# The row of the key bias in PSUM, its constant on ScalarE, and a new order of scalings and roundings

## The edit

The products of the key bias read the row from PSUM: from `pv[1]` for the first batch, and from the upper half of the bank `mb` afterwards, into which a transpose of 32 x 32 blocks puts it anew for each batch (`u_row` itself now holds the transposed blocks). Four of the eight products go ahead of the maxima of half 1, one goes behind each of the last four maxima. ScalarE adds the constant `cqk`. The two splits of u go ahead of the maxima of half 1. The outputs of half 1 are scaled ahead of the subtraction of half 1's maximum. ScalarE rounds the last two chunks of half 1 between the g tiles. In the prologue GpSimd makes `wb`, and the products and the splits of g have another order.

```diff
+        u_everywhere = mb[:, C:2 * C]
+        u_first = pv[1][:, 0:C]
...
+            pool.wait_ge(wout_loaded, 16)
+            pool.wait_ge(bv_loaded, 16)
+            nc.gpsimd.tensor_tensor(wb[:], wout[:], bv_row[:].unsqueeze(1).broadcast_to([P, CB, C]),
+                                    ALU.mult).then_inc(wb_ready, 1)
...
+            def key_bias(b, par):
+                act.wait_ge(sk_step, KT * (b + 1))
+                nc.scalar.activation(sk[par][:], sk_sum[:], ACT.Identity, bias=cqk[:, 0:1]).then_inc(sk_ready, 1)
...
                     for th in range(HALVES):
                         round_tokens(b + 1, 1 - par, th)
+                    key_bias(b + 1, 1 - par)
                 for c in range(CHUNKS):
                     exp_chunk(h + 1, 1, c)
-                    if c > 0:
+                    if 0 < c < CHUNKS - 1 or (c > 0 and last):
                         round_p(h + 1, 1, c - 1)
...
                 if not last:
-                    round_p(h + 1, 1, CHUNKS - 1)
                     for t in range(GT):
                         round_g(b + 1, t)
+                        if t % 2 == 0:
+                            round_p(h + 1, 1, CHUNKS - 2 + t // 2)
...
+            def spread_u_row(b):
+
+                dve.wait_ge(sub_done, CHUNKS * (HALVES * b + 1))
+                nc.vector.transpose(u_everywhere, u_row[:]).then_inc(u_row_moved, 1)
+
-            def key_bias_step(b, kt, home=tok):
+            def key_bias_step(b, kt, home=tok, row=u_everywhere):
 
                 dve.wait_ge(tok_loaded, 16 * (b + 1))
+                if row is u_everywhere:
+                    dve.wait_ge(u_row_moved, b)
+                    dve.wait_ge(sk_ready, b)
                 wait(dve, sk_step, KT * b + kt)
                 nc.vector.scalar_tensor_tensor(
-                    out=products[:], in0=home[:, kt, :], scalar=1.0, in1=u_row[:],
+                    out=products[:], in0=home[:, kt, :], scalar=1.0, in1=row,
                     op0=ALU.mult, op1=ALU.mult, accum_out=sk_sum[:, kt:kt + 1]).then_inc(sk_step, 1)
-
-            def key_bias(b, par):
-                dve.wait_ge(sk_step, KT * (b + 1))
-                nc.vector.tensor_scalar(out=sk[par][:], in0=sk_sum[:], scalar1=cqk[:, 0:1], scalar2=None,
-                                        op0=ALU.add).then_inc(sk_ready, 1)
...
                 if not first:
                     denominators(h - 1)
+                if not last:
+                    spread_u_row(b)
+                if not first:
+                    if not last:
+                        for kt in range(KT // 2):
+                            key_bias_step(b + 1, kt)
+                    for cb in range(CB):
+                        split_u(h - 1, cb)
                 for kt in range(1, KT):
                     max_step_of(b, 1, kt)
-                    if not first and kt <= CB:
-                        split_u(h - 1, kt - 1)
-                    if not last and kt >= KT // 2:
-                        for n in range(2):
-                            key_bias_step(b + 1, 2 * (kt - KT // 2) + n)
-                if not last:
-                    key_bias(b + 1, 1 - par)
+                    if first:
+                        key_bias_step(b + 1, kt - 1)
+                        if kt == KT - 1:
+                            key_bias_step(b + 1, kt)
+                    elif not last and kt >= KT // 2:
+                        key_bias_step(b + 1, kt)
                 maximum_everywhere(h + 1)
-                for c in range(CHUNKS):
-                    subtract_max(h + 1, 1, c)
                 if not first:
                     for ob in range(CB):
                         scale_output(b - 1, 1, ob)
+                for c in range(CHUNKS):
+                    subtract_max(h + 1, 1, c)
```

More of the change, by code:

```diff
@@ L191, in attention_program @@
         sk_ready = sem("sk_ready")
+        u_row_moved = sem("u_row_moved")
         max_step = sem("max_step")
@@ L447, in _ @@
                     round_tokens(0, 0, t // 2, tok_first)
+            key_bias(0, 0)
             def batch(b, par, first=False, last=False):
@@ L670, in _ @@
             dve.wait_ge(u_row_full, 1)
-            nc.vector.tensor_copy(u_row[:], pv[1][:, 0:C]).then_inc(u_row_ready, 1)
+            nc.vector.transpose(u_row[:], u_first).then_inc(u_row_ready, 1)
             dve.wait_ge(w_cols_ready, 2)
-            dve.wait_ge(u_row_ready, 1)
-            for t in range(CB):
+            for t in range(GT):
                 split_g(0, t)
[L676 to L684, removed]
+                if t == CB - 1:
+                    for kt in range(KT // 2):
+                        key_bias_step(0, kt, tok_first, u_first)
+            for kt in range(KT // 2, KT):
+                key_bias_step(0, kt, tok_first, u_first)
             dve.wait_ge(wb_ready, 1)
@@ L955, in batch @@
                         pe.wait_ge(u_row_ready, 1)
+                        pe.wait_ge(sk_step, KT)
                         for c in range(CB):
```

## What the kernel has to compute

```python
qkv = jnp.einsum('oc,bchw->bohw', w_in, x) + b_in[None, :, None, None]
q, k, v = jnp.split(qkv, 3, axis=1)
scores = jnp.einsum('bchw,bcHW->bhwHW', q, k)
scores = scores.reshape(b, h, w, h * w) / math.sqrt(c)
attn = jax.nn.softmax(scores, axis=-1).reshape(b, h, w, h, w)
h = jnp.einsum('bhwHW,bcHW->bchw', attn, v)
out = jnp.einsum('oc,bchw->bohw', w_out, h) + b_out[None, :, None, None]
return out + x
```

## Where the time went without the edit

| what | before |
|---|---|
| time, median of 3 (lowest to highest) | 2108.69 us (2107.66 to 2108.82) |
| profiled execution, its span | 2109.21 us, 2107.4 us |
| TensorE busy (matmuls) | 1852.3 us, 88% |
| VectorE busy | 1761.2 us, 84% |
| GpSimd busy | 1607.0 us, 76% |
| ScalarE busy | 1160.0 us, 55% |
| TensorE waiting for the scaled outputs, for g_lo | 178.7 us, 68.7 us |
| first score tile of half 0 taken by ScalarE, two batches in a row | at 1001.19 and 1065.68 us |
| 48 matmuls of the scores of half 1 in a row | 10.88 us |

### Its profile

How to read it: one execution, slowest core, us unless ns; L and a number is a source line. 1 busy time by engine, 2 the same in 40 slices (tenths; PEclk the granted TensorE clock), 3 DMA queues, 4 the chain that set the end, 5 groups by cost and what they waited for, 6 DMA issues and landing times.

```text
span 2107.4 us, 27162 instructions
## 1 busy us (share of the span) xinstructions
PE 1852.3 (88%) x7732; PEld 1504.0 (71%) x7732; DVE 1761.2 (84%) x2987; ACT 1160.0 (55%) x1473; POOL 1607.0 (76%) x706
## 2 busy tenths in 40 slices
PE   8589988889888898888998888988889888899888
PEld 7467766677666687666776667766668766677667
DVE  6798888888888988889887888878898788987887
ACT  5455654555645646455565455565564655556544
POOL 2767977779777788777797777977778877778776
PEclk9799999999999999999999999999999999999999
DMA  3011110111110111101111011111011110111100
GB/s 108 10 51 51 60 60 26 44 50 60 60 54 17 60 50 60 60 10 60 50 60 60 22 49 50 60 60 44 27 60 50 60 60 10 60 50 60 60 20 30
DMA packets 69846, 102.89 MB, mean 49 GB/s; under 512 B 3328, under 2 KB 36480, under 8 KB 69760
## 3 DMA queue, kind: packets, MB, share of 16 engines
q1 hardware_dynamic: 68944, 101.85, 14.6%
q10 hardware_dynamic: 816, 0.27, 0.1%
HBM read 68.55 MB, written 33.55 MB: 48 GB/s over the span
## 4 chain that ended last, share of the span: by engine, by line
PE 55%; DVE 28%; issue 14%; ACT 2%; DVEq 1%; POOL 0%; ACTq 0%; POOLq 0%
PE ring L787 38%; PE pv L901 16%; DVE products L619 8%; DVE s L598 5%; DVE o L638 2%; DVE u_lo L630 1%; DVE den L583 1%; DVE g_lo L611 1%; DVE mb L546 1%; DVE m L540 1%; DVE mx_t L526 1%; DVE mb L528 1%; ACT s L414 1%; DVE mb L554 1%; DVE dsum_t L552 1%
## 5 line engine op out<-in xcount | busy, mean ns | idle before, releaser
L296 POOL TENSOR_TENSOR e_lo<-s,e_hi 128x1024 fp32r<-128x1024 f32 x254 | 602.3, 2400 | 127.0 <-ACT e_hi L428 127.0
L421 ACT ACTIVATE s<-s 128x1024 f32<-128x1024 f32 x256 | 270.5, 1057 | 560.0 <-DVE s L598 555.5
L414 ACT ACTIVATE s<-ring,sk 128x512 f32<-128x512 f32 x512 | 350.6, 693 | 357.4 <-PE ring L787 357.4
L619 DVE SCALAR_TENSOR_TENSOR products<-tok,u_row 128x256 f32<-128x256 f32 x248 | 414.0, 1670 | 4.5
L320 POOL TENSOR_TENSOR o<-o,res 128x1024 f32<-128x1024 f32 x63 | 151.0, 2397 | 326.8 <-DVE o L638 326.8
L901 PE MATMUL pv<-e_hi,xt_lo 128*128 128x512 f32 x1008 | 392.5, 389 | 0.0
L901 PE MATMUL pv<-e_lo,xt_hi 128*128 128x512 f32 x1008 | 392.4, 389 | 0.0
L901 PE MATMUL pv<-e_hi,xt_hi 128*128 128x512 f32 x1008 | 392.4, 389 | 0.0
L521 DVE TENSOR_TENSOR mx<-mx,s 128x512 f32<-128x512 f32 x384 | 266.8, 695 | 113.0 <-ACT s L414 108.6
L787 PE MATMUL ring<-x_hi,g_lo 128*128 128x512 f32 x1024 | 317.2, 391 | 5.7 <-DVE g_lo L611 5.7
L308 POOL TENSOR_TENSOR dsum<-dsum,s 128x1024 f32<-128x1024 f32 x126 | 302.7, 2402 | 18.1
(11 more groups left out here) (109 smaller groups left out, 2605.1 us busy)
## 6 DMA issues: line engine op xcount, KB each, us to landing
raw<-in_x SPq DMA_DIRECT2D x64, 512.0 KB, 5.2
out<-o SPq DMA_DIRECT2D x63, 512.0 KB, 3.2
tok<-in_x_tok SPq DMA_DIRECT2D x31, 1024.0 KB, 5.3
s<-in_x_tok SPq DMA_DIRECT2D x1, 1024.0 KB, 9.1
tok<-in_L_conv_w_in SPq DMA_DIRECT2D x1, 512.0 KB, 3.8
tok<-in_L_conv_w_out SPq DMA_DIRECT2D x1, 256.0 KB, 9.3
tok<-in_L_conv_w_in SPq DMA_DIRECT2D x1, 256.0 KB, 7.5
wout_t<-in_w_out_t SPq DMA_DIRECT2D x1, 256.0 KB, 7.6
```

Of the source, the lines that this page charges most:

```text
L296: nc.gpsimd.tensor_tensor(e["lo"][:, part, :], s[j][:, part, :], e["hi"][:, part, :].bitcast(F32), ALU.subtract).then_inc(e_lo, 1)
L414: nc.scalar.activation(s[j][:, kt, :], ring[kt % RING][:], ACT.Identity, bias=sk[par][:, kt:kt + 1]).then_inc(scores_out, 1)
L421: nc.scalar.activation(s[j][:, part, :], s[j][:, part, :], ACT.Exp, scale=SCALE).then_inc(exp_done, 1)
L619: nc.vector.scalar_tensor_tensor(out=products[:], in0=home[:, kt, :], scalar=1.0, in1=u_row[:], op0=ALU.mult, op1=ALU.mult, accum_out=sk_s ...
```

## Expected

The prediction took TensorE's waits for VectorE, slowed by key-bias products, as the bound: 9.1 us saved at each of 31 batch changes, about 280 us, gives 1829 us. It took 1832 us for possible small losses, range 1812 to 1880.

## Measured

The edit saved 15.8% of the run time.

| | before | after |
|---|---|---|
| time, median (lowest to highest) | 2108.18 us (2107.6 to 2108.82, 4 runs) | 1773.95 us (1773.88 to 1774.1, 4 runs) |
| ratio after to before | | 0.8415, 95% interval 0.84 to 0.8429 |
| span of the profiled execution | 2107.4 us | 1772.1 us |
| mean granted clock of TensorE | 0.937 | 0.996 |

The account below looks back on a forecast made before the run.

Parts of the forecast that it names:

- TensorE waits for VectorE where half 1 meets the next projections: Between half 1 and the next projections: 5.9 us for scaled outputs, slow matmuls, 1.1 us for g_lo; about 9.7 us per batch.
- the floor is 54.4 us per image: TensorE in each batch: 240 matmuls at 0.227 us take only 54.4 us of the 64.5 us.
- The products are slow from contention with GpSimd over SBUF: Key-bias products on VectorE: 1.67 us each beside GpSimd, 0.42 us without; PSUM input makes eight cost about 10 us less.
- Scaling ahead of the subtraction gives 4.6 us to the projections: End of half 1 on VectorE: scaled outputs there near 1041, before wanted at 1048.6; exponentials lose 1.3 us.
- VectorE's chain ends 9.3 us earlier: Subtraction, denominators, u_lo and g_lo at the end of half 1 finish about 9.3 us earlier per batch.
- a wait of about 1 us ahead of the outputs: TensorE before the outputs of the next projections: perhaps 1 us of wait is left.
- the maximum of half 1, which was put at 1036: Last maximum of half 1 on VectorE: comes near 1036 instead of 1045.4, with the bias add gone too.
- A batch of the kernel before costs 64.5 us: Whole batch before the change: 64.5 us, of which about 9.7 us is lost where half 1 meets the next projections.
- 9.1 us was forecast: Saving at each of 31 batch changes: 9.1 us, about 280 us in all.
- The sum puts nothing outside the batch changes: Whole kernel: the forecast gain is only 9.1 us times 31 batch changes, about 280 us.
- Something might be taken back by tokens that land late or by GpSimd: Steady batches: late tokens or GpSimd may take a little back, so 1832 us was taken instead of 1829.
- the forecast's sum: Whole kernel: 9.1 us times 31 batch changes, about 280 us saved, giving 1829 us.

## Looking back

### Why the prediction was right in its mechanism and wrong in its size

The main cause of the gain is the bank of the key bias row. With the row in SBUF each of the 248 products took 1.67 us, with it in PSUM 0.416 us, 10 us of VectorE's time per image. Putting the row back into SBUF and leaving all else of the change gave 2120.57 us; moving the row to PSUM and leaving the old orders in the batches gave 1775.61 us, against 1773.95 us for the whole change. So the row's bank is worth 326 to 347 us and the orders inside the batches 1.7 us.

What the forecast said, point by point:

- *TensorE waits for VectorE where half 1 meets the next projections, and the floor is 54.4 us per image.* Right. After the change an image costs 54.40 us, 240 matmuls at 0.2267 us, and TensorE waits for nothing between 100 and 1700 us.
- *The products are slow from contention with GpSimd over SBUF, and an input in PSUM avoids it.* Right. With the row in SBUF the products ended just under 0.3 us behind the end of a GpSimd instruction (965.49 and 965.78 us, 968.02 and 968.30 us), as did all 218 slow ones of that run and all 187 of the kernel before; one that began just as a GpSimd instruction ended took 0.43 us, and those of the prologue, with GpSimd idle, took 0.42 us. The page SBUF — State Buffer of the Trainium skill, section Who interferes with whom, has this as a rule: a VectorE instruction with two SBUF inputs contends with a GpSimd instruction that reads SBUF, one with at most one SBUF input and outside the 2-port perf modes doesn't, and who issues first blocks the other. The traces agree on all three: 1670 ns against 416 ns, and three GpSimd instructions that took 7.52 us together with such products between them and 7.14 us with products whose row was in PSUM. No run took GpSimd's work away, so that it is GpSimd rests on these coinciding times, and on the 187 products with the row in PSUM that ran wholly inside a GpSimd instruction and took 0.43 us at most.
- *Scaling ahead of the subtraction gives 4.6 us to the projections.* True of the wait, empty for the time. Made alone on the kernel before, it cut the wait for the scaled outputs from 5.9 to 1.5 us and the kernel took 2207.88 us, 100 us longer. What sets the next image is the end of VectorE's chain (subtraction, denominators, u_lo, g_lo), and scaling is part of that chain wherever it stands. With the row in PSUM and the old place of the scaling, the outputs were scaled 3.7 us before their bank was wanted.
- *VectorE's chain ends 9.3 us earlier, which leaves a wait of about 1 us ahead of the outputs.* This is the step that failed. The chain ends 10.9 us earlier: measured from the copy of the residual, the first g_lo starts 38.16 us later instead of 49.02 us. Of the 1.6 us that were missed, 1.3 us come ahead of the maximum of half 1, which was put at 1036 where the trace, laid over that of before, has 1034.7. Most of that is idle time which the sum left out: before, VectorE stood 1.23 us ahead of the first maximum of half 1 for ScalarE's scores, and the transpose and the four products moved there fill it. With the row in PSUM and the old orders 0.90 us of it were left, and g_lo started 0.6 us later than in the whole change. The wait of 1 us was also rounded up: TensorE's outputs started at 1061.3 before, 9.3 us earlier is 1052.0, and without a wait the g tiles end near 1051.3, which gives 0.7 us. So no wait is left, and each image takes 54.4 us instead of the 55.4 us that were reckoned. This is 30 us over 30 images. The range didn't allow for it either: no wait at all, 10.1 us saved at each of 31 batch changes, gives an estimate of 1796 us, below its lower end of 1812.
- *A batch of the kernel before costs 64.5 us.* That was one pair of batches. Every fourth batch took 66.0 us, with a wait of 2.2 us for g_lo where the others had 1.1 us and matmuls at half pace behind it; the mean is 64.88 us. Together with the last point a steady image saved 10.48 us where 9.1 us was forecast, 314.5 us over 30 images instead of 273.
- *The sum puts nothing outside the batch changes.* The start saved 7.8 us up to the copy of the first residual, the first batch change 10.8 us, the end 2.2 us. With the row in SBUF and the old orders, so that the new prologue, the constant on ScalarE and the transpose were left, the kernel took 2101.53 us, 6 us less than before. The end goes with the place of the scaling: it took 56.2 us in each kernel that scales ahead of the subtraction, and 58.4 us in each that doesn't.
- *Something might be taken back by tokens that land late or by GpSimd.* Nothing was: TensorE waits for neither between 100 and 1700 us. GpSimd is busy for 90% of the span, and its last x_lo is done 1.8 us before TensorE needs any of it (987.0 against 988.86 us).

In sum, 41 of the 53 us that the forecast's sum fell short by lie in the steady images, 12 in the start, the first change and the end.

### What to carry to other kernels

If a VectorE instruction is several times slower inside the loop than in the prologue, look at what GpSimd does in the same microseconds, and move one of two SBUF inputs to PSUM: a 0.42 us transpose per image took 10 us off the engine that TensorE waited for. Before moving work out of the way of a wait, follow the chain to the last wait of the stage. Here the longer wait (5.9 us) was not the binding one, and shortening it alone cost 100 us. Where two waits followed each other here, twelve matmuls at half clock ahead of the second wait cost nothing, and the same number behind it cost 2.4 us per image. And when a stall goes, ask whether the bound of the next engine is reached; if it is, forecast that floor, and read the period before from many batches.

### What the runs showed of the hardware that was not expected

A stall can move the slow clock onto matmuls that matter. With the scaling alone moved ahead of the subtraction in the kernel before, TensorE stood idle for 9.1 us per image and was granted 0.50 of full speed, the 1.2 GHz level, ahead of and behind the restart, and twelve matmuls took about 5.3 us instead of 2.7 us (1.05 us for the pairs that take 0.61 to 0.62 us at full clock). The page TensorE: Matmul & The Clock Gate of the Trainium skill, section HAM oscillation — how this bites in real kernels, tells of the same pattern, idle spells between bursts of matmuls and each burst starting cold; these rows agree with it.

With no waits TensorE ran at a granted clock of 1.00 for 110 us in a row, busy for all of it, while GpSimd was busy for 92% (101.50 us) and VectorE for 83% (91.15 us). Three engines were busy at once for most of the time, and the matmuls of the scores took 389 ns on average in the steady batches, as in the kernel before.
